# In scale as four full-height products with a block-diagonal route, and no products behind the last main product

### Which function is being tuned?

```python
h = gelu(embedding @ W0 + b0); h = gelu(h @ W1 + b1)
att = softmax(h @ W2 + b2)                        # 32 x 8
agg_w = einsum('bk,koi->boi', att, weight)        # 128 x 128 for each sample
y = einsum('boi,bih->boh', agg_w, x) + (att @ bias_k)[:, :, None]
yf = y.reshape(-1, 2048)
routing = softmax(yf @ gate_w.T)                  # tokens x 8
in_scale = routing @ in_channel_scale             # tokens x 2048
out_scale = routing @ out_channel_scale           # tokens x 2048
out = x + ((yf * in_scale) @ sign(weight_ffn).T * out_scale + bias)
```

### Which lines change?

The transposed route is kept by four ScalarE copies, one for each row set, each into its own block of a wide tile that is zero elsewhere (block-diagonal). One in scale product then takes all 128 rows and the 512 columns of that tile and makes the scale of four chunks in one bank; there are four of them, and each signals VectorE by itself. The host lays out the in scales to suit. The 19 products at the end are gone. To make room, the small inputs of the start (`mlp_in`, `h1`, `h2`) share space with other tiles; GpSimd clears the two wide tiles at the start.

```diff
-        routeT = [sb(f"routeT{i}", [P, T], F32R) for i in range(2)]
+        routeT = [sb(f"routeT{i}", [P, SETS, T], F32R) for i in range(2)]
...
-        mlp_in = sb("mlp_in", list(mlp.shape))
+        mlp_in = bias_rows[:, 0:mlp.shape[1]]
...
+            for i in range(2):
+                nc.gpsimd.memset(routeT[i][:, :, :].bitcast(F32), 0.0).then_inc(constants, 1)
             pool.wait_ge(constants, CONSTANTS - 1)
...
             def keep_route(q, odd):
                 act.wait_ge(route_mm, q + 1)
-                nc.scalar.activation(routeT[odd][:, :], routeT_ps, ACT.Copy).then_inc(route_ready, 1)
+                for g in range(SETS):
+                    nc.scalar.activation(routeT[odd][rows(g), g, :], routeT_ps[rows(g), :],
+                                         ACT.Copy).then_inc(route_ready, 1)
...
-                pe.wait_ge(route_ready, q + 1)
+                pe.wait_ge(route_ready, SETS * (q + 1))
...
                 for c in range(GC):
-                    for g in range(NG):
-                        done = nc.tensor.matmul(ring[g][:, chunk(c)], stack[rows(g), 0, chunk(c)],
-                                                routeT[odd][rows(g), :], start=True, stop=True)
-                        if c == GC - 1:
-                            done.then_inc(scale_mm, 1)
+                    nc.tensor.matmul(ring[c][:, :], stack[:, 0, chunk(c)],
+                                     routeT[odd][:, :, :].rearrange("p s t -> p (s t)"),
+                                     start=True, stop=True).then_inc(scale_mm, 1)
...
-                    done = nc.tensor.matmul(ring[n][:, :], routeT[odd][rows(n), :], stack[rows(n), 1, :],
+                    done = nc.tensor.matmul(ring[n][:, :], routeT[odd][rows(n), n, :], stack[rows(n), 1, :],
                                             start=True, stop=True)
...
             steps(pe, step)
 
-            flat = signs[:, 0, 0, :]
-            for lanes, times in ((16, 10), (32, 9)):
-                line = flat.rearrange("p (a l s) -> p l a s", l=lanes, s=RUN)
-                to = ring[0][:, :].rearrange("p (l a s) -> p l a s", l=lanes, s=RUN)
-                for _ in range(times):
-                    nc.tensor.matmul(to, halves[1][:, 0, 0, :], line, start=True, stop=True)
```

More of the change, by code:

```diff
@@ L93, in adaln_ffn @@
         is_low = sb("is_low", [P, 1])
-        h1 = sb("h1", [P, B])
-        h2 = sb("h2", [P, B])
         att = sb("att", [B, E])
         warm = sb("warm", [1, 1])
-        mlp_in = sb("mlp_in", list(mlp.shape))
+        mlp_in = bias_rows[:, 0:mlp.shape[1]]
         ends = np.cumsum([0, B, P, P, E, 1, 1, E, P])
@@ L102, in adaln_ffn @@
                                                  for i, rows in enumerate((P, P, P, P, P, P, B, E)))
+        h1, h2 = (results[0][:, i * B:(i + 1) * B] for i in range(2))
         att_wide = results[0][0:B, 0:B * E].rearrange("b (c e) -> b c e", e=E)
@@ L189, in adaln_ffn @@
         block = ctx.enter_context(nc.Block())
-        CONSTANTS = 5 + 2 + 3
+        CONSTANTS = 5 + 2 + 3 + 2
         STEPS = 6
@@ L201, in group, with rows @@
             return slice(g * GC, (g + 1) * GC)
+        def rows(g):
+            return slice(g * R, (g + 1) * R)
         sums = [(g * GC, (g + 1) * GC) for g in range(NG - 1)] + [(NC - GC, NC - GC // 2), (NC - GC // 2, NC)]
@@ L226, in _ @@
         def _(sp):
-            sp.dma_start(mlp_in[:, :], mlp).then_inc(mlp_in_done, DMA)
+            sp.dma_start(mlp_in, mlp).then_inc(mlp_in_done, DMA)
             sp.dma_start(gate[:, 0:NC * E], gate_w).then_inc(gates_in, DMA)
@@ L389, in _ @@
             act.wait_ge(hidden, 1)
-            nc.scalar.activation(h1[:, :], ring[0][:, 0:B], ACT.Gelu, bias=b0c).then_inc(gelu_done, 1)
+            nc.scalar.activation(h1, ring[0][:, 0:B], ACT.Gelu, bias=b0c).then_inc(gelu_done, 1)
             act.wait_ge(hidden, 2)
-            nc.scalar.activation(h2[:, :], ring[1][:, 0:B], ACT.Gelu, bias=b1c).then_inc(gelu_done, 1)
+            nc.scalar.activation(h2, ring[1][:, 0:B], ACT.Gelu, bias=b1c).then_inc(gelu_done, 1)
             act.wait_ge(warmed, 1)
@@ L507, in route_transpose @@
                                  unit_r[:, :], start=True, stop=True).then_inc(route_mm, 1)
-            def rows(g):
-                return slice(g * R, (g + 1) * R)
             def in_scale(q, odd, first=False):
-                pe.wait_ge(route_ready, q + 1)
+                pe.wait_ge(route_ready, SETS * (q + 1))
                 pe.wait_ge(y_ready, NS * (q + 1))
@@ L551, in _ @@
             pe.wait_ge(gelu_done, 1)
-            nc.tensor.matmul(ring[1][:, 0:B], w1, h1[:, :], start=True, stop=True).then_inc(hidden, 1)
+            nc.tensor.matmul(ring[1][:, 0:B], w1, h1, start=True, stop=True).then_inc(hidden, 1)
             keep_warm(5)
             pe.wait_ge(gelu_done, 2)
-            nc.tensor.matmul(ring[2][0:B, 0:E], h2[:, :], w2, start=True, stop=True).then_inc(hidden, 1)
+            nc.tensor.matmul(ring[2][0:B, 0:E], h2, w2, start=True, stop=True).then_inc(hidden, 1)
             keep_warm(18)
@@ L814 @@
            a["L0_cond_b1"][:, None], np.broadcast_to(a["L0_cond_b2"], (B, E)), a["L0_cond_bias_k"]]
-    scales = np.stack([a["L0_ffn_in_channel_scale"].reshape(E, -1, 512), a["L0_ffn_out_channel_scale"].reshape(E, -1, 512)])
+    scales = np.stack([a["L0_ffn_in_channel_scale"].reshape(E, 4, -1, P_).transpose(0, 2, 1, 3).reshape(E, -1, 512),
+                       a["L0_ffn_out_channel_scale"].reshape(E, -1, 512)])
     sets = scales.shape[2]
```

### Where does the old version spend its time?

One profiled execution on the slowest core, in us unless ns is written; L12 is line 12 of the kernel. 1 busy time (PEld: TensorE's weight loads), 2 busy tenths in 40 slices (PEclk: granted clock), 3 DMA queues, 4 the chain that ended last, 5 costly groups with the idle time before them and its releaser, 6 DMA issues.

```text
span 1150.2 us, 19549 instructions
## 1 busy us (share of the span) xinstructions
PE 1144.9 (100%) x6995; PEld 953.0 (83%) x6995; DVE 581.6 (51%) x1433; ACT 212.2 (18%) x430; POOL 187.2 (16%) x164
## 2 busy tenths in 40 slices
PE   8999999999999999999999999999999999999999
PEld 6888888888888888888888888888888888888887
DVE  5545555445565445555454654455554546544541
ACT  5921011111111110111111111111111111111110
POOL 4311011111011110111110111101111101111010
PEclk8999999999999999999999999999999999999999
DMA  9921221111211211211112112112111121121100
GB/s 332 386 101 53 66 72 52 65 57 55 75 57 57 72 53 62 75 54 60 57 55 75 57 57 75 54 57 75 57 57 57 55 75 61 53 75 56 57 37 37
DMA packets 50966, 87.54 MB, mean 76 GB/s; under 512 B 5476, under 2 KB 9732, under 8 KB 50951
## 3 DMA queue, kind: packets, MB, share of 16 engines
q1 hardware_dynamic: 50208, 87.21, 22.1%
q10 hardware_dynamic: 742, 0.11, 0.1%
HBM read 53.72 MB, written 33.58 MB: 76 GB/s over the span
## 4 chain that ended last, share of the span: by engine, by line
PE 98%; DMA 1%; ACT 1%; POOL 0%; issue 0%; ACTq 0%; DVE 0%; POOLq 0%
PE main L610 81%; PE ring L483 8%; PE small L495 3%; PE ring L520 2%; PE spare L483 1%; PE ring L529 1%; PE small L502 1%; DMA bias_part_table<-results 1%; PE ring L640 0%; PE main L540 0%; ACT signs L343 0%; PE small L506 0%; ACT bias_rows L357 0%; ACT L395 0%; PE ring L552 0%
## 5 line engine op out<-in xcount | busy, mean ns | idle before, releaser
L610 PE MATMUL main<-signs,halves 128*128 128x512 f32 x4096 | 945.0, 388 | 0.0
L610 PEld LDWEIGHTS main<-signs,halves 128*128 128x128 f32 x4096 | 763.0, 188 | 153.4 <-issue 0.7
L308 POOL TENSOR_TENSOR xs<-xs,bias_rows 128x512 f32<-128x512 f32 x128 | 174.3, 1394 | 900.3 <-PE spare L483 892.5
L725 DVE TENSOR_TENSOR results<-main,out_scale 128x512 f32<-128x512 f32 x128 | 88.3, 689 | 287.5 <-PE main L610 224.4
L676 DVE TENSOR_TENSOR y<-ring,bias_y 128x512 f32<-128x512 f32 (+1 forms) x128 | 76.8, 622 | 218.6 <-PE ring L483 215.8
L729 DVE TENSOR_TENSOR results<-results,xs 128x512 f32<-128x512 f32 x128 | 105.8, 826 | 13.7 <-POOL xs L308 0.5
L349 ACT ACTIVATE halves<-y 128x512 fp32r<-128x512 f32 x128 | 79.8, 633 | 164.2 <-DVE y L688 164.2
L483 PEld LDWEIGHTS ring<-mixed,xs 128*128 128x128 f32 x896 | 105.0, 192 | 3.7 <-DVE mixed L660 1.4
L362 ACT ACTIVATE gate_parts<-small 128x128 f32<-128x128 f32 x32 | 8.8, 276 | 537.5 <-PE small L495 537.5
L483 PE MATMUL ring<-mixed,xs 128*128 128x128 f32 x896 | 105.7, 275 | 1.2 <-DVE mixed L660 1.2
L683 DVE TENSOR_TENSOR halves<-y,halves 128x512 fp32r<-128x512 f32 x128 | 88.0, 688 | 9.1 <-ACT halves L349 3.0
(11 more groups left out here) (87 smaller groups left out, 200.0 us busy)
## 6 DMA issues: line engine op xcount, KB each, us to landing
xs<-in_x SPq DMA_DIRECT2D x128, 256.0 KB, 3.1
out<-results SPq DMA_DIRECT2D x128, 256.0 KB, 2.5
w_loaded<-in_ffn_wT SPq DMA_DIRECT2D x16, 1024.0 KB, 8.4
bias_y<-bias_table SPq DMA_DIRECT2D x30, 64.0 KB, 3.5
out_scale<-in_scales SPq DMA_DIRECT2D x1, 512.0 KB, 4.8
mix_w<-in_mixT SPq DMA_DIRECT2D x1, 512.0 KB, 5.6
mlp_in<-in_mlp SPq DMA_DIRECT2D x1, 217.0 KB, 2.5
gate<-in_gate_w SPq DMA_DIRECT2D x1, 64.0 KB, 2.4
```

The source lines that it names most:

```text
L308: nc.gpsimd.tensor_tensor(xs[odd][:, columns(n)], xs[odd][:, columns(n)], bias_rows[:, columns(n)], ALU.add).then_inc(x_biased, 1)
L610: done = nc.tensor.matmul(main[n % 2][:, :].rearrange("p (l a s) -> p l a s", l=LANES, s=RUN), halves[odd][:, k, half, :], signs[:, n, k, ...
L725: nc.vector.tensor_tensor(results[n % 2][:, :], main[n % 2][:, :], out_scale[:, columns(n)], ALU.mult).then_inc(scaled, 1)
```

### How fast was the old version?

| | |
|---|---|
| time, median of 3 runs | 1151.72 us (1151.59 to 1154.34) |
| time of the profiled execution | 1151.97 us |
| its span | 1150.2 us |
| TensorE products (PE), busy | 1144.9 us, 100% |
| TensorE weight loads (PEld), busy | 953.0 us, 83% |
| VectorE (DVE), busy | 581.6 us, 51% |
| ScalarE (ACT), busy | 212.2 us, 18% |
| GpSimd (POOL), busy | 187.2 us, 16% |
| PE's share of the chain that ended last | 98% |
| granted TensorE clock, mean | 0.997 |

### Faster or slower?

The edit hardly moved the run time (+0.35%).

The kernel after takes 1156.15 us (median of 6 runs, 1155.69 to 1156.92), beside it the kernel before 1152.11 (1151.59 to 1154.34): a ratio of 1.0035, 95% interval 1.0024 to 1.0046, so that the kernel is slower, by 0.24 to 0.46%. The forecast was 1155.6 us and slower.

The account below looks back on a forecast made before the run. The prediction took TensorE's stream to bound the kernel: 32 blocks at 0.14 to 0.18 us add 4.5 to 5.8 us, the end gives back 1.1, about +4 us, so 1155.6 us, range 1151.3 to 1158.8.

Parts of the forecast that it names:

- TensorE is the limit, so the block is priced by how long it holds the stream: In scale between main products: TensorE's products have 98% of the chain that ended last, so time holding its stream counts.
- The new block costs four paces of a main product, 0.90 us: New in scale block: four products of the main product's shape, 4 x 0.226 = 0.90 us, 0.18 us more a step.
- The old block costs 0.72 us and main products restart some 0.04 us late behind it: Old block of 16 small products: 0.72 us including the gap ahead; some 0.04 us taken off for late main product restarts.
- The four copies of the route are not waited for: ScalarE's route copies in each step: about 1.1 us, done by 1101.9, ahead of 1102.77, so nothing waits for them.
- The first step adds some tenths: First step: copies and half-clock products may add some tenths of a us.
- The earlier signal to VectorE buys nothing: Signals after in scale products: no gain, as the halves are wanted only at the next step.
- The end gives back 1.1 us: End of the kernel: without the 19 products, the last store is done near 1148.8 instead of 1149.9, about 1.1 us gained.
- The sum: Whole kernel: +4.5 to +5.8 us for the blocks, -1.1 for the end, about +4 us.

### Why was the prediction right?

**The main cause.** The four full-height products hold TensorE's stream longer than the sixteen small ones: from the transposed route to the next sample's y a step takes 21.88 us after and 21.72 us before, 0.16 us more in nearly every one of the 31 steps that hold such a block, about 5 us in all. (The forecast counted 32; the first sample's block lies ahead of the main products.) With the small products put back and everything else left as changed, that stretch was 21.72 us again and the time 1152.47 us instead of 1156.15. That is 3.7 us of the 5. The rest stays open; in that kernel's profiled execution, its slowest, main products ran at a slower pace in two of three steps. With the new in scale and the end products both present the kernel took 1157.14 us beside 1152.33, so that the in scale part alone costs 4.8 us.

**TensorE is the limit, so the block is priced by how long it holds the stream: right.** PE's products had 98% of the chain that ended last before, and 97% after. Cutting each of the four products to half of its columns took the block from 0.92 to 0.47 us and the time from 1156.15 to 1142.41: what TensorE streams there comes out of the time nearly one to one (31 x 0.45 = 14.0 us expected, 13.7 measured).

**The new block costs four paces of a main product, 0.90 us: right.** It is 0.92. Three quarters of the operand are zeros, and they take as long as any numbers: 0.23 us for each product, the pace of the main products. The old products put 16 x 128 = 2048 columns through in 0.60 us, the new ones 4 x 512 = 2048 columns in 0.92: the same count of columns, but before on row sets that overlapped. The Trainium skill ("TensorE: Matmul & The Clock Gate", "Part 3: Packing small matmuls — row/col tiling") says that products on different row sets run concurrently and that four of 32 rows and 512 columns ran 3.07 times as fast. The trace agrees in kind; here the gain in columns per time is 0.92 / 0.60 = 1.5 for products of 128 columns, and 0.92 / 0.76 = 1.2 with the costs around the block.

**The old block costs 0.72 us and main products restart some 0.04 us late behind it: right in sum, with two small errors that cancel.** Measured against the new block the trace gives 0.76: 0.60 for itself, 0.08 (the forecast had 0.12) in the ten main products and the gap ahead of it, and 0.08 (the forecast had 0.04) in the 82 main products behind it. Both of these go when the products have full height, and come back with the small ones (18.68 us for the 82 main products in the kernels with small products, 18.60 with large ones). Single starts place them at the two seams. From the start of the last main product to the first in scale product it is 0.31 us before and 0.23 after; from the first main product behind the block to the second it is 0.34 us before and 0.24 after. The weight loads show the first seam: before, those of the small products start only with the block, at 1102.89, while those of the full-height ones start 0.23 us ahead of their first product (1107.83). The two lines are of the kernel before and of the kernel after:

```profile
1102.89 0.53 PEld L520 LDWEIGHTS ring<-routeT,stack 32*128 32x128 f32 x16 [0.34 <-issue]
1107.60 0.88 PEld L522 LDWEIGHTS ring<-routeT,stack 128*128 128x128 f32 x4
```

The Trainium skill ("TensorEngine Tiling (Array Packing)", "Key Properties") says that a change of tiling mode drains TensorE; the 0.16 us around the small products agree with such a drain at entry and exit, but no run shows that it is one. The change saved these 0.16 us a step and paid 0.32 for the block itself.

**The four copies of the route are not waited for: right in the steady steps.** They run from 1105.72 to 1106.87, and the first weight load of the block is at 1107.60. PE is shown waiting for them once, 1.4 us, in the preparation of the first sample, where it waited 0.8 us for the single copy before.

**The first step adds some tenths: right in this execution, but it varies.** The forecast blamed the copies and products at half clock. The second transposed route comes at the same time in both (48.26 us beside 48.27). That doesn't show the copies to be free up to there, as the kernel before had stood longer at half clock in its profiled execution: its granted clock was 0.73, 0.50 and 0.92 in the three stretches of 4 us from 20 us on, beside 0.93, 0.64 and 1.00. What the trace does show is later: the four copies stand among ScalarE's sign operations, which are still making the weights for the first step's main products. Keeping this second route takes ScalarE 1.13 instead of 0.25 us, the last two signs start at 60.07 instead of 59.06, and TensorE's weight loads wait for the first of them, in the timeline of the kernel after:

```profile
60.07 1.99 ACT L347 ACTIVATE signs<-w_loaded 128x1024 fp32r<-128x1024 f32 x2
...
61.16 0.52 PEld L611 LDWEIGHTS main<-signs,halves 128*128 128x128 f32 x3 [0.49 <-ACT signs L347]
```

The 82 main products behind the block take 18.85 us there instead of the 18.60 of later steps: 0.25 us. With the end products put back into the changed kernel it was 0.13. The wait is not the copies' alone: the kernel before had none, but without its end products, still with the single copy, the stretch was 0.67 us longer in the first step; its TensorE had got there 1.66 us earlier, and ScalarE had waited for weights from memory. In the kernel with the small products put back the same place shows a plain wait, in its timeline of PE:

```profile
51.01 9.90 PE L613 MATMUL main<-signs,halves 128*128 128x512 f32 x42
61.74 9.26 PE L613 MATMUL main<-signs,halves 128*128 128x512 f32 x40 [0.82 <-ACT signs L347]
```

There ScalarE had also waited 0.75 us for the last weights from memory, so not all of that is the copies'. How much of the 1.4 us between that kernel (1152.47) and the kernel before without its end products (1151.05) is theirs stays open: no run changed the copies alone.

**The earlier signal to VectorE buys nothing: nothing in the trace speaks against it.** VectorE's product by the in scale started 0.42 us behind the first new product (1108.25 and 1107.83), 0.70 us behind the first old one (1103.59 and 1102.89), and the main products that need its results come one step later. The signals were not taken apart in a run.

**The end gives back 1.1 us: right.** It was 0.96 us by the two traces (from the last store's issue to the end 3.92 and 2.96 us), 1.0 by the runs of the changed kernel with and without the end products (1157.14 and 1156.15 us), and 1.3 by those of the kernel before (1152.33 and 1151.05).

**The sum.** Blocks +5.0, first step +0.25, end -1.0, and -0.3 for the last 96 main products, which the forecast didn't know of (below): about +3.9 us, the difference of the two spans (1154.1 and 1150.2). The medians differ by 4.0. The forecast of about +4 had the mechanism and its large terms right, the block and the end. That it came within 0.6 us was helped by luck: 32 blocks instead of 31, the first step that was left out of the sum and the 0.3 that it didn't know of nearly cancel. Nor is it settled that the kernel is slower by over 0.3%, as the forecast held most likely: the interval of the ratio is 0.24 to 0.46%.

### What carries over to other kernels?

Where TensorE's stream is full, count the columns that a block streams and whether they overlap on different row sets, not its instructions: a block-diagonal operand turns sixteen products into four, but the zeros are streamed at full price. Price a block by a stretch that holds main products on both sides of it; its own start and end alone showed twice the true difference (0.32 for 0.16 us). Work added to an engine with idle time can still lengthen the one stage where that engine is the limit, as ScalarE is in the first step here, where TensorE waited for its signs.

### What did the runs show of the hardware that was not expected?

Equal main products keep one of two paces for long stretches. The last 96 take 22.06 us to the last multiplication in the kernel before, in that without end products and in that with half of the columns, 22.04 in that with the small products put back, and 21.76 and 21.74 us in the two with the full new block; the last in scale block stands one step earlier. It follows neither the end products nor, with the halved products on the slow side, the height of the products. In the kernel with the small products put back, 36 main products took 8.23 us instead of 8.13 in two of three steps; so they did in five steps of the kernel before without its end products and in four of that with half of the columns, and in none of the other three profiled executions. The granted clock was 1.00 in the last blocks of 32 products at either pace. What chooses the pace is open.

The start is not the same in each execution. In the kernel before the granted clock fell in the stretch that holds TensorE's wait for the first route; without the end products, with the same program up to there, it stayed at 1.00. The rows are stretches of 4 us with their length, PE's busy time and its products, the granted clock, the DMA share and GB/s, first of the kernel before, then of that without the end products:

```profile
20.00:24.00 4.00, 3.08 (x38) 0.73 1.05 390
24.00:28.00 4.00, 4.00 (x28) 0.50 1.06 382
```

```profile
20.00:24.00 4.00, 3.08 (x38) 1.00 1.05 387
24.00:28.00 4.00, 3.95 (x39) 1.00 1.06 382
```

In the first of the two, at 1.2 instead of 2.4 GHz there, the second transposed route came 1.66 us later (48.27 beside 46.61). One step on 0.97 us of that were left, as the earlier one then waited for signs whose weights were still arriving (0.39 us in TensorE's row, 0.65 in ScalarE's). The times of whole executions don't show it: of the kernel before, ten runs at a mean granted clock of 1.00 have a median of 1152.17 us and six at 0.997 one of 1152.27.
